# Attention scores on 32 array rows a head, in pairs, with the masked key stack filled by DMA

**Trace summary.** The page is one execution under the profiler, slowest core; times in us unless marked ns, Lnnn a source line. Parts: engine busy times, 40 slices in busy tenths (PEclk is TensorE's granted clock), DMA queues, the critical chain, the costliest instruction groups (busy, mean ns, idle before and its releaser), DMA issues.

```text
span 1242.7 us, 25307 instructions
## 1 busy us (share of the span) xinstructions
PE 1045.0 (84%) x6717; PEld 739.9 (60%) x6718; DVE 740.6 (60%) x1659; ACT 770.0 (62%) x1787; POOL 507.3 (41%) x922
## 2 busy tenths in 40 slices
PE   4648889999999999999997899999925683799990
PEld 3524445555555555555543788888823463799990
DVE  7757567666676776666763544434458891455545
ACT  3425767788787877887875455555536450566653
POOL 2038773333323323332324033333331477366663
PEclk9879999999999999999998999999976797899995
DMA  9941110000000000000012311111161111455526
GB/s 200 174 61 43 36 39 4 2 0 0 0 0 0 0 0 0 0 0 0 1 34 103 99 48 44 43 47 43 32 190 36 54 52 52 125 141 140 141 75 203
DMA packets 77048, 70.18 MB, mean 56 GB/s; under 512 B 8428, under 2 KB 63480, under 8 KB 76982
## 3 DMA queue, kind: packets, MB, share of 16 engines
q1 hardware_dynamic: 67462, 52.09, 17.8%
q0 software_dynamic: 8864, 16.94, 4.1%
q10 hardware_dynamic: 656, 0.34, 0.1%
HBM read 40.40 MB, written 30.31 MB: 57 GB/s over the span
## 4 chain that ended last, share of the span: by engine, by line
PE 66%; POOL 11%; ACT 6%; DMA 5%; issue 5%; DVE 4%; SPq 2%; ACTq 0%; POOLq 0%
PE psum L1473 11%; PE psum L1454 10%; PE psum L1414 10%; POOL sorted_rows L1596 8%; PE psum L1358 6%; PE psum L1315 5%; PE psum L1230 3%; PE psum L1437 3%; DMA bias_rows<-bias_p 3%; PE psum L1232 3%; PE psum L1231 3%; ACT pT L1139 2%; PE psum L1304 2%; ACT kz L1107 2%; PE psum L1417 2%
## 5 line engine op out<-in xcount | busy, mean ns | idle before, releaser
L810 DVE TENSOR_REDUCE mpart<-psum 128x4 f32<-128x512 f32 x576 | 364.0, 686 | 181.7 <-PE psum L1417 104.2
L1139 ACT ACTIVATE pT<-psum 128x512 f32<-128x512 f32 (+3 forms) x768 | 338.5, 500 | 132.4 <-PE psum L1473 125.2
L1473 PE MATMUL psum<-qm,kz 128*128 128x512 f32 (+2 forms) x768 | 289.5, 406 | 9.6 <-ACT pT L1139 8.6
L1680 POOL TENSOR_SCALAR_AFFINE_SELECT pT<-pT 128x128 f32<-128x128 f32 x512 | 150.3, 304 | 338.8 <-ACT pT L1139 333.3
L1414 PE MATMUL psum<-kz,qs 128*128 128x512 f32 x576 | 236.3, 425 | 20.0 <-ACT qs L1110 17.3
L1473 PEld LDWEIGHTS psum<-qm,kz 128*128 128x128 f32 x768 | 140.4, 191 | 75.9 <-ACT pT L1139 58.2
L1454 PE MATMUL psum<-pT,Vs 128*32 128x512 f32 (+3 forms) x1536 | 164.5, 500 | 16.6 <-POOL pT L1680 16.5
L1414 PEld LDWEIGHTS psum<-kz,qs 128*128 128x128 f32 x576 | 107.8, 189 | 116.7 <-DVE mpart L810 80.3
L1596 POOL DMA_INDIRECT sorted_rows<-rows,slot_i x128 | 126.2, 986 | 81.8 <-issue 36.2
L1618 POOL DMA_INDIRECT expert_rows<-yo,destf x71 | 68.9, 970 | 159.4 <-ACT yo L1012 154.2
L1628 POOL DMA_INDIRECT expert_rows<-pyo,destf x78 | 92.8, 1189 | 62.3 <-DVE pyo L734 47.7
(11 more groups left out here) (218 smaller groups left out, 1774.1 us busy)
## 6 DMA issues: line engine op xcount, KB each, us to landing
praw<-in_w SPq DMA_DIRECT2D x39, 256.0 KB
yback<-expert_rows SPq DMA_DIRECT2D x16, 512.0 KB, 7.4
sorted_rows<-pad_rows SPq DMA_DIRECT2D x1, 5070.0 KB, 59.2
px<-sorted_rows SPq DMA_DIRECT2D x39, 130.0 KB, 3.1
sorted_rows<-pad_rows SPq DMA_DIRECT2D x1, 4615.0 KB, 29.9
xg<-sorted_rows SPq DMA_DIRECT2D x71, 65.0 KB, 1.8
wst<-in_W SPq DMA_DIRECT2D x4, 1024.0 KB, 6.6
xres<-in_x SPq DMA_DIRECT2D x4, 512.0 KB, 8.5
```

The costliest lines, as they stand in the source:

```text
L810: nc.vector.reduce_max(mpart[:, :, i, jt], psum[:, bank, :].rearrange("p (j k) -> p j k", j=HPG), AX).then_inc(sem("ring_vec"), 1)
L1139: nc.scalar.activation(pT[:, (g % 4) * HPG + j, 0:width], psum[:, bank, skip:skip + width], ACT.Exp, scale=HD ** -0.5).then_inc(sem("exp_d ...
L1473: nc.tensor.matmul(psum[:, 4 + (NB * n + u) % SCORES, 0:width + skip], kz[n % 2][:, j, jt * P:(jt + 1) * P], qm[n % 2][:, q0 - skip:q0 + w ...
L1680: nc.gpsimd.affine_select(out=blk, in_=blk, compare_op=ALU.is_ge, fill=0.0, base=0, pattern=[[1, P]], channel_multiplier=-1).then_inc(sem( ...
```

**Starting point.**

- time, median of 3: 1235.68 us (1235.36 to 1235.91)
- time of the profiled execution: 1244.88 us
- its span: 1242.7 us
- busy: TensorE, ScalarE, VectorE, GpSimd: 1045.0, 770.0, 740.6, 507.3 us
- mean granted TensorE clock: 0.938 of full speed

**Task.**

```
q, k, v = split_heads(x @ w.T + (x @ a.T @ b.T) / 16)      # each, 4 x 16 x 1024 x 8
scores = einsum('bhqd,bhkd->bhqk', q, k) / sqrt(8)
scores = where(causal, scores, -inf)
attn = softmax(scores, axis=-1)
ctx = einsum('bhqk,bhkd->bhqd', attn, v)
...
x = x + attention(xn) + moe_ffn(xn)      # then a layer with a recurrence and a second mixture of experts
```

**Patch.** A score for the exponentials takes its weights and its queries from the 32 partitions of its head alone, instead of all 128 with zeros. TensorE issues these scores in pairs of heads, then the units of the ring that belonged to either. ScalarE copies each half of the transposed keys once, into `kst`, and from round 0 on SyncE starts four DMAs a half that place it into the four blocks of `kz`; the zeros there remain from the two first rounds, whose keys are still copied by ScalarE. The second half of the keys is transposed one round earlier than before. `psum` bank 4 is now written as `RING`, which is 4.

```diff
--- before.py
+++ after.py
@@ -149,6 +149,7 @@
 
 
         kz = [at(f"kz{i}", Z + 16384 * i, [HPG, SEQ], F32R) for i in range(2)]
+        kst = [at(f"kst{i}", Z + 159744 + 2048 * i, [CHUNK], F32R) for i in range(2)]
         QK = at("QK", Z + 32768, [2, NIT, TPB * HPG, HD])
         Vn = at("Vn", Z + 65536, [NIT, TPB, HPG * HD])
         qs = [at(f"qs{i}", Z + 81920 + 4096 * i, [SEQ], F32R) for i in range(2)]
@@ -293,8 +294,6 @@
                 while nxt and given < len(a) and (given + 1) * sum(cost_b) <= len(a) * sum(cost_b[:u + 1]):
                     units.append((u, a[given]))
                     given += 1
-                if u == 6 and nxt:
-                    units.append((u, ("k", 1)))
                 if u == 7 and n >= 1:
                     units.append((u, ("o", 1)))
                 if u == 27 and n >= 0:
@@ -303,13 +302,15 @@
                     units.append((u, ("k", 0)))
                 if u in (36, 38) and nxt2:
                     units.append((u, ("q", (u - 36) // 2)))
-                if u in (41, 44) and nxt:
+                if u == 40 and nxt2:
+                    units.append((u, ("k", 1)))
+                if u in (42, 44) and nxt:
                     units.append((u, ("m", int(u == 44))))
             return units
 
         by_vector = ("A", "o")
 
-        FRONT = [(0, ("k", 0)), (0, ("q", 0)), (0, ("q", 1))]
+        FRONT = [(0, ("k", 0)), (0, ("k", 1)), (0, ("q", 0)), (0, ("q", 1))]
         BACK = [(0, ("o", 1))]
 
         def ring_before(n):
@@ -483,6 +484,23 @@
             sp.wait_ge(sem("bias_rows_out"), 16)
             sp.dma_start(bz[0:3, :], bias_rows).then_inc(sem("bz_in"), 16)
 
+            def key_stacks(n, turn):
+
+                if n < 0 or n + 2 >= NIT:
+                    return
+                for half in range(2):
+                    wait(sp, "ring_sca", upto(n, ("k", half)), PER_SCA, turn)
+                    if turn is not None:
+                        sp.sem_inc(sem("sync_waited"), 1)
+                    wait(sp, "b_full", NB * n + (32 if half == 0 else NB), NB, turn)
+                    if turn is not None:
+                        sp.sem_inc(sem("sync_waited"), 1)
+                    for j in range(HPG):
+                        r = slice(32 * j, 32 * j + 32)
+                        sp.dma_start(kz[n % 2][r, j, half * CHUNK:(half + 1) * CHUNK].bitcast(F32),
+                                     kst[half][r, :].bitcast(F32)).then_inc(sem(f"kz_in{half}"), 16)
+
+            attention_iterations(sp, key_stacks)
             sp.wait_ge(sem("ring_full"), all_upto(NIT - 2, ("m", 1)))
             for n in range(4):
                 src = (W1, W3)[n // 2].rearrange("e d f -> d e f")[:, 4 * (n % 2):4 * (n % 2) + 4, :]
@@ -1098,14 +1116,14 @@
                 wait(a, "ring_full", idx, PER_ALL, turn)
                 kind, half = w[0], w[1]
                 r = slice(half * CHUNK, (half + 1) * CHUNK)
-                if kind == "k":
-                    m = n + 2 if half == 0 else n + 1
-
-                    if m >= 2:
-                        wait(a, "b_full", NB * (m - 2) + (32 if half == 0 else NB), NB, turn)
+                if kind == "k" and n < 0:
                     for j in range(HPG):
-                        last = nc.scalar.activation(kz[m % 2][:, j, r], psum[:, bank, :], ACT.Copy,
+                        last = nc.scalar.activation(kz[n % 2][:, j, r], psum[:, bank, :], ACT.Copy,
                                                     scale=cst[:, C_HEAD + j:C_HEAD + j + 1])
+                elif kind == "k":
+                    if n >= 1:
+                        wait(a, f"kz_in{half}", 64 * n, 64, turn)
+                    last = nc.scalar.copy(kst[half][:], psum[:, bank, :])
                 elif kind == "q":
                     last = nc.scalar.copy(qs[n % 2][:, r], psum[:, bank, :])
                 else:
@@ -1135,7 +1153,7 @@
 
                             wait(a, "pv_done", NGROUPED * n + g - 3, NGROUPED, turn)
                         _, width, skip = b_columns(g)
-                        bank = 4 + (NB * n + u) % SCORES
+                        bank = RING + (NB * n + u) % SCORES
                         nc.scalar.activation(pT[:, (g % 4) * HPG + j, 0:width], psum[:, bank, skip:skip + width],
                                              ACT.Exp, scale=HD ** -0.5).then_inc(sem("exp_done"), 1)
                     if u == 3 and n >= 1:
@@ -1407,10 +1425,12 @@
                     m = n + 1
 
                     if (i, jt) == (0, 0):
-                        count = upto(m - 2, ("q", 1)) if m - 2 >= -1 else len(FRONT)
+                        count = upto(m - 2, ("k", 1)) if m - 2 >= -1 else len(FRONT)
                         wait(pe, "ring_sca", count, PER_SCA, turn)
-                    if (i, jt) == (TPB // 2, TPB // 2):
-                        wait(pe, "ring_sca", upto(n, ("k", 1)), PER_SCA, turn)
+                        if m >= 2:
+                            wait(pe, "kz_in0", 64 * (m - 1), 64, turn)
+                    if (i, jt) == (TPB // 2, TPB // 2) and m >= 2:
+                        wait(pe, "kz_in1", 64 * (m - 1), 64, turn)
                     last = nc.tensor.matmul(psum[:, bank, :], qs[m % 2][:, i * P:(i + 1) * P],
                                             kz[m % 2][:, :, jt * P:(jt + 1) * P], start=True, stop=(i != jt))
                     if i == jt:
@@ -1423,9 +1443,8 @@
                     wait(pe, "o_taken", 2 * n + 1 - half, 2, turn)
                     src = oT[:]
                 elif w[0] == "k":
-                    m = n + 2 if half == 0 else n + 1
-                    wait(pe, "tok_ready", m + 1, 1, turn)
-                    src = tk[m % 2][:].rearrange("p x r -> p (x r)")
+                    wait(pe, "tok_ready", n + 3, 1, turn)
+                    src = tk[n % 2][:].rearrange("p x r -> p (x r)")
                 elif w[0] == "q":
                     wait(pe, "tok_ready", n + 3, 1, turn)
                     src = tq[n % 2][:].rearrange("p x r -> p (x r)")
@@ -1461,24 +1480,29 @@
                 fills = {}
                 for u, w in ring_units(n):
                     fills.setdefault(u, []).append(w)
-                for u in range(NB):
+                def scores(u):
+                    g, j = divmod(u, HPG)
+                    if u == 0:
+                        wait(pe, "ring_sca", upto(n - 1, ("m", 1)), PER_SCA, turn)
+                    if not (n == 0 and u < SCORES):
+                        wait(pe, "exp_done", NB * n + u + 1 - SCORES, NB, turn)
+                    r = slice(32 * j, 32 * j + 32)
+                    jt = GROUPED[g][1]
+                    q0, width, skip = b_columns(g)
+                    nc.tensor.matmul(psum[:, RING + (NB * n + u) % SCORES, 0:width + skip],
+                                     kz[n % 2][r, j, jt * P:(jt + 1) * P],
+                                     qm[n % 2][r, q0 - skip:q0 + width],
+                                     start=True, stop=True).then_inc(sem("b_full"), 1)
+
+                for u in range(0, NB, 2):
                     if n >= 0:
-                        g, j = divmod(u, HPG)
-                        if u == 0:
-                            wait(pe, "ring_sca", upto(n - 1, ("m", 1)), PER_SCA, turn)
-                        if not (n == 0 and u < SCORES):
-                            wait(pe, "exp_done", NB * n + u + 1 - SCORES, NB, turn)
-                        jt = GROUPED[g][1]
-                        q0, width, skip = b_columns(g)
-                        nc.tensor.matmul(psum[:, 4 + (NB * n + u) % SCORES, 0:width + skip],
-                                         kz[n % 2][:, j, jt * P:(jt + 1) * P],
-                                         qm[n % 2][:, q0 - skip:q0 + width],
-                                         start=True, stop=True).then_inc(sem("b_full"), 1)
-                    if u == 1 and n >= 1:
+                        scores(u)
+                        scores(u + 1)
+                    if u == 0 and n >= 1:
                         pv(n - 1, turn, NGROUPED - 1)
-                    if n >= 0 and u % HPG == HPG - 1 and u > HPG:
+                    if n >= 0 and u % HPG == 2 and u > HPG:
                         pv(n, turn, u // HPG - 1)
-                    for w in fills.get(u, ()):
+                    for w in fills.get(u, []) + fills.get(u + 1, []):
                         ring_fill_signal(n, turn, w, cn)
 
             def ring_fill_signal(n, turn, w, cn):
```

**Effect.** The edit cost 9.4% of the run time.

The changed kernel takes 1353.15 us (median of 4, 1341.66 to 1358.67) against 1235.77 us: 1.0938 times the kernel before, 95% interval 1.0865 to 1.1011. It was forecast at 1182 us, faster.

What follows compares the result with a forecast made beforehand. TensorE's issue order, with ScalarE's copies in between, was taken to set the 35.56 us attention round. Gains of 4.8 and 2.0 less 1.5 us, cut to 3.6 us over fifteen rounds (54 us), gave 1182 us, range 1148 to 1216.

Steps and rivals of the forecast that it cites:

- That two heads on different rows overlap: Attention scores for the exponentials: two heads on different array rows run together, halving 9.6 us a round, a gain of 4.8 us.
- The sum: Per attention round: 4.8 + 2.0 - 1.5 = 5.3 us at best, two thirds taken as 3.6 us, 54 us over fifteen rounds.
- The relief of ScalarE: Masked key copies in attention: ScalarE sheds 4.3 us a round, of which 2.0 us lie on the chain of waits.
- The wait of a pair: A pair's second score waits on TensorE for an exponential while reductions' units stand behind it; costs 1.5 us a round.
- hardly shrinks: VectorE's gap of about 6 us between rounds stays nearly fixed, so only two thirds of 5.3 us a round is gained.
- The strongest way to a slower kernel: Scores don't overlap and pairs' waits starve VectorE by 3 us a round beyond the copies' 2.0, about 1251 us; slower 0.10.

**Why the prediction was wrong.**

**Main cause.** The kernel became 9.4% slower by three costs, each taken away on the chip in turn. About 4.0% came from a loop that ScalarE had to fetch again at each turn: with 16 spare instructions ahead of it the ratio to the kernel before fell from 1.094 to 1.054. 3.8% came from running the scores for the exponentials on 32 array rows: with all 128 rows instead it fell to 1.016. 2.3% came from issuing them in pairs: singly, it fell to 0.9935. What is then left, the placing of the keys by DMA and the transposes of their second half a round earlier, gained 0.65%. The shares hold in this order only, since the pieces act on each other: the 32 rows put alone into the kernel before, with scores issued singly, took it from 1237 to 1560 us.

**That two heads on different rows overlap** was right. Two scores of 512 queries took 0.50 us on 32 rows against 0.63 us on 128. But the gain was mis-sized and its price left out. It was put at half of the 9.6 us that the scores had on the chain of waits, 4.8 us a round; the records give about 3 us, and on the chain of a round at full clock the scores still held 9.8 us (25.6% of 38.41 us). And TensorE, passing between scores on 32 rows and transposes and reductions' matmuls on 128, stood without weights loaded ahead for 5.65 us a round more. The round at full clock, 38.4 us, fell to 36.8 us with 128 rows, so the 32 rows cost 1.6 us net where 4.8 us were to be gained (5.65 less 3 is 2.65 us; about 1 us of that standing held nothing up). The sum had no term for these passages: this is the first failed step. The evidence that was used, weighted sums on 32 columns, showed overlap within a group, not the price of entering and leaving it. The Trainium skill, page "TensorEngine Tiling (Array Packing)", section "Key Properties", says that a change of tiling mode drains the engine; the holes ahead of the scores' weight loads, 0.26 us on average and gone with 128 rows, agree with it, though the trace doesn't name their reason.

**The clock** had no term either. It was 1.00 in every round of the kernel before (which lie from about 100 us of its span on, not from about 180). With 32 rows it fell to 0.73, 0.86 and 0.85 in the first three rounds and to 0.50 just behind attention, even after the fetches described below were gone; with 128 rows it stayed at 0.96 or above in the rounds. Of the 47.8 us that 128 rows gave back, about 24 us are 15 rounds at 1.6 us, about 12 us lie behind attention, where that kernel needed 600.2 instead of 612.6 us, and the rest mostly in those first rounds. That the fall follows from the 32 rows is shown, since the one line moved it; by which property of them it follows is not.

**The position of a loop** was not thought of, and no row of the trace before could show it. The change took nine instructions out ahead of ScalarE's loop of two rounds and twelve out of it (counted in the two programs). In every turn three instruction packets then appeared, ScalarE stood for 4.4 us, TensorE stood for 2.6 us of them, and the round took 44.5 to 53 us instead of 38.4. Most of that is the clock: behind each stop TensorE ran at about half clock, for 7 us in a round of 44.5 us and for 26.5 us in one of 53 us. Of the 48 us that five such rounds took too long, the stops are about 12 us and the clock the rest (an estimate from the busy time of TensorE in these rounds). With 16 spare instructions, and the transfers of the keys as they were, all this was gone and the kernel took 1307 instead of 1353 us. Shifting the loop in the kernel before, by 240 instructions, brought the packets there too, at 1.3 to 1.8 us a turn; TensorE's stops were then 0.7 us at most, and its clock stayed at 1.00 in the steady rounds. The Trainium skill, page "Runtime: NRT & Kernel Launch", section "Instruction fetch mechanics", says that instructions are held in two pages of 256 and that a taken branch to a target outside them forces a fetch. Both runs agree with it: moved by 16, the loop is turned without packets, and moved by 240 in the other kernel, with them.

**The relief of ScalarE** was right in kind and half the size. The copies of the keys fell as said, but of the 2.0 us a round that they were said to have on the chain only 0.9 us came off: the kernel with the new placing and earlier second half, but with scores on 128 rows issued singly, ran at 34.7 us a round against 35.6. Part of it was the reading: the 60 us of chain hold the copies of two rounds but only 1.7 rounds, and over two whole rounds the copies have 4.6%, or 1.6 us a round. The DMAs, 2.0 us each to land, were never in the way.

**The wait of a pair** for an exponential was right in kind, put at 1.5 us a round, and cost 2.1: in the kernel with pairs on 128 rows the chain leaves TensorE for ScalarE for 2.1 us a round, and issued singly never. Where it cost was missed. The gap between two rounds' reductions was taken as one that "hardly shrinks"; with pairs it grew from 5.0 to 7.3 us. In that gap TensorE stops twice ahead of a pair until an exponential is done, and the chain is away from it for 0.8 and 1.0 us (439.08 to 439.89 and 441.94 to 442.96 us), most of the 2.3 us. Two key units that stand in the gap were a rival cause; with them moved out it shrank by 0.4 us only.

**The sum** has a slip: two thirds of 5.3 us are 3.5 us, not 3.6, so 53 us and not 54 over fifteen rounds, which changes nothing.

**The strongest way to a slower kernel** was named as scores that don't overlap at all, for 1251 us. They overlapped, and it was slower all the same, by 117 us and not by 15.

**What to carry to other kernels.**

Here small matmuls on a part of the array, two at a time between full-array work, cost more than their overlap gave: count the passages to and from full-array work before counting the overlap, and test the layout alone first. When a kernel with loops changes its time and some turns are longer than others, look for instruction packets and for "issue" holes at the turn, and shift the loop by a few instructions before judging the change itself. A gap that looks fixed should be followed through its own waits when the order of issue is changed.

**What the runs showed of the hardware that was not expected.**

- The changed kernel went from 1353 to 1307 us by 16 instructions ahead of a loop that do nothing for the result.
- With single scores on 32 rows between units on 128, TensorE's records covered all of a round of 70.94 us, and its mean granted clock in it was 0.58 (between the levels of 1.2 and 2.4 GHz). The same order on 128 rows ran at 1.00 in 35.6 us. Records that cover all of the time do not show that the clock is kept.
- Going from 128 to 32 rows with the same 48 scores of a round cost 11.2 us a round issued singly (35.6 to 46.8 us, the latter at a clock of 0.98) and 1.6 us as 24 pairs (36.8 to 38.4 us, clock 1.00; there the keys were also placed by DMA). The order of issue set most of the price of a part of the array.
- A single stop of 2.6 us of TensorE was followed by 7 us at a clock of 0.52 in one round and by 26.5 us at 0.50 in another, so the stop itself was the smaller part of its cost.
